# Query and key parts stored pair by pair, and eight stack loads of long rows for twelve of short rows

## The chip, the cores and the metric

The kernel runs on one core of one Trainium2 chip. The metric is the device time of one execution in microseconds (us). DRAM in this text is the device memory that the kernel's internal tensors `q_d` and `k_d` lie in; SBUF is the on-chip memory with 128 rows (partitions).

## The reference

Three layers over 32 batches, each with a 256 x 256 activation `x` (float32):

```python
x = x + tanh(g_xattn[0]) * L0_xattn(layernorm(x), ctx, ctx, mask)      # layer 0
x = x + tanh(g_ffn[0]) * L0_ffn(layernorm(x))                          # a recurrence over batches
x = x + tanh(g_xattn[1]) * L1_xattn(layernorm(x), ctx, ctx, prob, mask)  # layer 1
x = x + tanh(g_ffn[1]) * L1_ffn(layernorm(x))                          # layer 2
```

The two cross attentions have 16 heads of 16 dimensions, 256 queries and 120 keys from `ctx`. `L1_ffn` is a self attention (256 keys) beside a mixture of 8 experts. In all three layers the scores of a head are

```python
logits = einsum('bhqd,bhkd->bhqk', q, k) / sqrt(16)
```

with softmax over the keys.

## The kernel before, in words

Layer `L` runs as a software pipeline over the 32 batches (`steps`, L326): in one step batch `m` has its scores, probabilities and products, batch `n = m + 1` has its queries, keys and values made, batch `l = m - 1` is written out. All engines carry the same step body, ordered by hand, and meet at semaphores.

Scores are made with more precision than one product of the PE's rounded type (float32r) gives. A query is split into a high and a low part, and so is a key (`qhl`, `khl`; the high parts by ScalarE in `high`, L623, the low ones by VectorE in `low`, L827). Head pairs are handled together (`PAIRS` = 8, even and odd head of a pair by parity). For a pair, `q_stack` and `k_stack` hold 96 rows of SBUF: for each parity three blocks of 16 dimensions, high, high, low for queries and high, low, high for keys, so that one matmul over 96 rows adds the three products of parts. The keys of the other parity stay zero in `k_stack`.

The parts come out of TensorE with the feature in the row (128 rows, two halves), and the stacks need other rows. So the way goes through DRAM, on SyncE's queue (`body`, L429), for each batch:

- four stores, `store_parts` (L407): queries high, queries low, keys high, keys low, each when its part is ready; the DMA is L409. Query stores are of 1 KB rows, 256 KB each; key stores are of 480-byte rows (120 KB) in layers 0 and 1 and of 1 KB rows in layer 2;
- one wait for the landing of all four (`parts_stored`, L414) and one for the scores of two batches ago, then twelve loads, `load_stacks` (L412, the DMA is L421): six into `q_stack` of 128 KB, six into `k_stack` of 60 KB (128 KB in layer 2). Each load writes 16 rows of SBUF, with eight pieces of 1 KB (or 480 bytes) in each, one for each pair.

Behind the loads on the same queue stand the store of layer 1's `x2` (L439), of the layer's output (L427) and of the hidden state (L444). TensorE's first instruction of the next step (`tops`, L1218) waits for `stack_loaded`, that is for all twelve loads. `tops` makes the scores once with queries as rows, for VectorE's row maxima (`maximum`, L852); `stacked` (L1259) makes them again with keys as rows, for the exponentials. In layer 2 the shifts of the softmax are moved into four more rows of `q_stack` by a DMA on ScalarE's queue (`move_shifts`, L668, L671): 32 rows of SBUF to 4. GpSimd's queue loads activations, context and masks.

The semaphore of a DMA rises by 16 when it has landed.

Of the kernel before, what the change touches and what calls it, by code (L numbers as in the profile page):

```python
# [7 lines left out]
F32 = mybir.dt.float32  # L8
F32R = mybir.dt.float32r
# [67 lines left out]
def flamingo_block(nc, io, out, B):  # L77
    ctx = ExitStack()
    with ctx:
        def sb(name, shape, dt=F32):  # L80
            return ctx.enter_context(nc.sbuf_tensor(name, shape, dt))
# [9 lines left out]
        hx_d = nc.dram_tensor("hx_d", [B, S, D], F32, kind="Internal").ap()  # L91
        x2_d = nc.dram_tensor("x2_d", [B, S, D], F32, kind="Internal").ap()
        x3_d = nc.dram_tensor("x3_d", [B, S, D], F32, kind="Internal").ap()
        q_d = [nc.dram_tensor(f"q_d{L}", [B, 2, D, S], F32, kind="Internal").ap() for L in range(3)]
        k_d = [nc.dram_tensor(f"k_d{L}", [B, 2, D, S2 if L < 2 else S], F32, kind="Internal").ap() for L in range(3)]

# [61 lines left out]

        STACK = 3 * HD * 2
        SHIFTED = STACK + 4
        k_stack = sb("k_stack", [P, 2, PAIRS, 2, S], F32R)
        vx = sb("vx", [P, 2, 2, H, VW])
        mask_i = sb("mask_i", [P, QT, S2], I32)
        mask_ti = sb("mask_ti", [P, S], I32)
# [71 lines left out]
        prob_loaded = signal("prob_loaded", 0, 16, 0)  # L238
        res_loaded = signal("res_loaded", 16, 16, 16)
        parts_stored = signal("parts_stored", 64, 64, 64)  # L240
        stack_loaded = signal("stack_loaded", 192, 192, 192)
        y_stored = signal("y_stored", 16, 16, 16)
        hx_stored = signal("hx_stored", 16, 0, 0)
        x2_stored = signal("x2_stored", 0, 16, 0)
# [157 lines left out]
        @block.sync  # L402
        def _(sp):
            for dst, src in first:
                sp.dma_start(dst, src).then_inc(first_in, 16)

            def store_parts(L, n, part, hl, ready, dst, N):  # L407
                sp.wait_ge(ready.sem, ready.at(L, n))
                sp.dma_start(dst[n, part].rearrange("(m p) t -> p m t", p=P),  # L409
                             hl[:, part, :, 0:N].bitcast(F32)).then_inc(parts_stored.sem, 16)  # L410

            def load_stacks(L, slot, n):  # L412

                sp.wait_ge(parts_stored.sem, parts_stored.at(L, n))  # L414
                sp.wait_ge(scores_made.sem, scores_made.at(L, n - 2))
                for stack, src, order in ((q_stack, q_d[L], (0, 0, 1)), (k_stack, k_d[L], (0, 1, 0))):
                    for par in range(2):
                        for i, part in enumerate(order):
                            rows = slice((3 * par + i) * HD, (3 * par + i + 1) * HD)
                            dst = stack[rows, slot] if stack is q_stack else stack[rows, slot, :, par, 0:KN[L]]  # L420
                            sp.dma_start(dst.bitcast(F32),  # L421
                                         src[n, part].rearrange("(j a d) t -> a d j t", a=2, d=HD)[par])\
                              .then_inc(stack_loaded.sem, 16)

            def store_y(L, l):
                sp.wait_ge(y_ready.sem, y_ready.at(L, l))
                sp.dma_start(tokens([x1_d, x3_d, out][L][l]), y[:]).then_inc(y_stored.sem, 16)  # L427

            def body(L, slot, m, n, l, r, p):  # L429
                if n is not None:  # L430
                    for part, ready in ((0, qh_ready), (1, ql_ready)):
                        store_parts(L, n, part, qhl, ready, q_d[L], S)
                if n is not None:
                    for part, ready in ((0, kh_ready), (1, kl_ready)):
                        store_parts(L, n, part, khl, ready, k_d[L], KN[L])
                    load_stacks(L, 1 - slot, n)
                if L == 1 and p is not None:
                    sp.wait_ge(x2_ready.sem, x2_ready.at(1, p))
                    sp.dma_start(tokens(x2_d[p]), x2[:]).then_inc(x2_stored.sem, 16)  # L439
                if l is not None:  # L440
                    store_y(L, l)
                if r is not None:
                    sp.wait_ge(hx_ready.sem, hx_ready.at(0, r))
                    sp.dma_start(tokens(hx_d[r]), hx[:]).then_inc(hx_stored.sem, 16)  # L444

            for L in range(3):
                steps(sp, L, lambda slot, m, n, l, r, p, number: body(L, slot, m, n, l, r, p))

                sp.wait_ge(y_stored.sem, y_stored.at(L, B - 1))
                if L == 0:  # L450
                    sp.wait_ge(hx_stored.sem, hx_stored.at(0, B - 1))
                if L == 1:
                    sp.wait_ge(x2_stored.sem, x2_stored.at(1, B - 1))
                if L < 2:
                    layer_end(sp, L)
# [315 lines left out]
        def _(dve):  # L771
# [308 lines left out]
            for L in range(3):  # L1080
                if L == 2:
                    split_rounds(2)
                    dve.memset(b_exp[:].bitcast(F32), 0.0).then_inc(bias_split, 1)
                    dve.memset(comb_hl[:].bitcast(F32), 0.0).then_inc(bias_split, 1)
                    dve.wait_ge(bias_split, 2)
                    bias = stage[(len(numbered) - 1) % 2][:, BIAS:BIAS + D]
                    for i in range(3):
                        lanes = slice(32 * i, 32 * i + E)
                        dve.tensor_copy(b_exp[lanes, :], bias[lanes, :]).then_inc(bias_split, 1)
                    dve.wait_ge(bias_split, 5)  # L1090
                    lanes = slice(32, 32 + E)
                    dve.tensor_tensor(b_exp[lanes, :], bias[lanes, :], b_exp[lanes, :].bitcast(F32), ALU.subtract)                        .then_inc(bias_split, 1)
                    dve.wait_ge(bias_split, 6)
                steps(dve, L, lambda slot, m, n, l, r, p, number: body(L, slot, m, n, l, r, p, number))
                if L == 0:

                    dve.memset(k_stack[STACK:STACK + 2, :, :, 0, :].bitcast(F32), 1.0).then_inc(shift_rows_set, 1)
                    dve.memset(k_stack[STACK:SHIFTED, :, :, 1, :].bitcast(F32), 1.0).then_inc(shift_rows_set, 1)
                    dve.wait_ge(shift_rows_set, 2)
                    dve.memset(k_stack[STACK:STACK + 2, :, :, 1, :].bitcast(F32), 0.0).then_inc(shift_rows_set, 1)  # L1100

                    dve.wait_ge(later_in, 16 * len(later))
                    dve.wait_ge(cell_final, 1)
                    dve.tensor_tensor(cu[:], work[:, 0, :].rearrange("p (t d) -> p t d", t=QT),
                                      row["bo_f"][:].unsqueeze(1).to_broadcast([P, QT, D]), ALU.add)\
                        .then_inc(cu_ready, 1)

                    dve.memset(vx[:, :, :, :, HD:HD + 1], 0.0).then_inc(cu_ready, 1)
                    dve.wait_ge(cu_ready, 2)
                if L == 1:  # L1110
                    dve.memset(vx[:, :, :, :, HD:HD + 1], 1.0).then_inc(cu_ready, 1)
                    dve.wait_ge(cu_ready, 3)
                if L < 2:
                    layer_end(dve, L)

        @block.tensor
        def _(pe):
# [100 lines left out]
            def tops(L, slot, m, u):  # L1218
# [9 lines left out]
                if L < 2:  # L1228
                    t, jj = divmod(u, 4)
                    mm(score[:, u % 2, 0:4 * S2].rearrange("p (h k) -> p h k", h=4), identb[:],  # L1230
                       mask_q[:, t, :].unsqueeze(1).to_broadcast([P, 4, S2]), start=True, stop=False)
                    for a in range(2):
                        j = 2 * jj + a
                        ins = mm(score[:, u % 2, a * 2 * S2:(a + 1) * 2 * S2].rearrange("p (h k) -> p h k", h=2),
                                 q_stack[0:STACK, slot, j, t * P:(t + 1) * P], k_stack[0:STACK, slot, j, :, 0:S2],
                                 start=False, stop=True)
                else:
                    t, j = divmod(u, PAIRS)
                    ins = mm(score[:, u % 2, :], q_stack[0:STACK, slot, j, t * P:(t + 1) * P],
                             k_stack[0:STACK, slot, j].rearrange("p a k -> p (a k)"))  # L1240
                ins.then_inc(tops_made.sem, 1)

            def shifts(L, m, n):
# [15 lines left out]
            def stacked(L, slot, u):  # L1259

                kq = KQ[L]
                j, kt = unit(L, u)
                depth = SHIFTED if L == 2 else STACK
                for par in range(2):
                    ins = mm(score[0:kq, u % 2, par * S:(par + 1) * S],
                             k_stack[0:depth, slot, j, par, kt * P:kt * P + kq], q_stack[0:depth, slot, j, :],
                             start=par == 0, stop=L == 2)
                return ins

# [311 lines left out]
```

## Time and profile before

| what | us |
|---|---|
| median of 3 runs | 3095.12 (3090.06 to 3097.81) |
| profiled execution | 3094.41 |
| its span, first to last instruction | 3092.5 |
| TensorE busy | 2754.9 (89%) |
| VectorE busy | 2018.3 (65%) |
| ScalarE busy | 1267.6 (41%) |

Layer 0 ends near 1140 us of the span and layer 1 near 1940. In a view of the chain, a row is a start, a length and what the time went to; "PE score L1122 x6" is six matmuls into the score banks. "SPq" is SyncE's queue; a row of its timeline gives start, length and how many DMAs were issued in it, and a DMA's time to landing counts from its issue. In the view of DMA packets a packet is one contiguous piece, or the 4 bytes that tell of completion.

### The profile page before, as it was taken

Reading aid. Unit: us, or ns where it says so; the run is one execution under the profiler, and the core shown is the slowest. Engines: PE = TensorE matmul, PEld = TensorE weight load, DVE = VectorE, ACT = ScalarE, POOL = GpSimd, SP = SyncE. Lnnn points to the kernel's source line nnn. Section 1 sums busy time; section 2 is a strip of 40 time slices with the busy share of each in tenths; the row PEclk is TensorE's granted clock in tenths of the full one; section 3 lists DMA queues with packets and bytes.
Section 4 is the critical chain, followed back from the end, with each engine's and each line's share of the span. In section 5 each row is a group of like instructions: output and inputs, shape, how many; then the busy total and the mean of one; then the engine's idle time right before and its main releaser. Section 6 shows DMA issues by size and latency. Waiting matters only on the chain.

```text
span 3092.5 us, 63605 instructions
## 1 busy us (share of the span) xinstructions
PE 2754.9 (89%) x19784; PEld 2121.7 (69%) x19784; DVE 2018.3 (65%) x4484; ACT 1267.6 (41%) x2724; POOL 1038.5 (34%) x1176
## 2 busy tenths in 40 slices
PE   2899899899899866999999999499999999999998
PEld 2677787787777754776776776366766676666765
DVE  4666656656656635777777776466666666666665
ACT  1333333333333322343343343155555555555554
POOL 2233433433433334444444442122222222222221
PEclk8999999999999988999999999699999999999999
DMA  5554454554454406777778775455455545655562
GB/s 139 109 107 93 105 109 92 105 105 96 103 105 97 82 28 130 166 160 158 164 161 162 162 159 112 97 103 109 89 103 103 105 92 103 106 100 96 103 104 58
DMA packets 350829, 346.31 MB, mean 112 GB/s; under 512 B 119112, under 2 KB 328176, under 8 KB 350640
## 3 DMA queue, kind: packets, MB, share of 16 engines
q1 hardware_dynamic: 316528, 250.53, 44.7%
q0 software_dynamic: 30288, 92.08, 10.6%
q10 hardware_dynamic: 3952, 2.93, 0.4%
q8 instruction: 34, 0.56, 0.1%
q14 instruction: 27, 0.22, 0.0%
HBM read 219.56 MB, written 124.78 MB: 111 GB/s over the span
## 4 chain that ended last, share of the span: by engine, by line
PE 72%; DVE 13%; issue 8%; DMA 3%; ACT 2%; POOL 2%; SPq 1%; DVEq 0%; ACTq 0%; POOLq 0%
PE score L1122 25%; PE dense L1122 20%; PE work L1122 13%; PE o_ps L1122 10%; DVE top L856 6%; DVE qhl L831 2%; PE work L1134 2%; DMA k_stack<-k_d 1%; PE dense L1360 1%; SPq L421 1%; DVE score L883 1%; PE work L1252 1%; DVE xn L823 1%; ACT probs L652 1%; ACT att_n L718 1%
## 5 line engine op out<-in xcount | busy, mean ns | idle before, releaser
L652 ACT ACTIVATE probs<-score 120x512 f32<-120x512 f32 (+1 forms) x1024 | 601.6, 599 | 765.1 <-PE score L1122 756.3
L856 DVE TENSOR_REDUCE top<-score 128x4 f32<-128x480 f32 (+1 forms) x1024 | 660.7, 669 | 367.9 <-PE score L1122 359.4
L1122 PE MATMUL score<-k_stack,q_stack 96*128 96x240 f32 (+1 forms) x1536 | 485.3, 390 | 32.6 <-DVE top L856 20.7
L1122 PE MATMUL dense<-parts_w,turned_parts 128*128 128x512 f32 (+1 forms) x1920 | 490.6, 375 | 0.5 <-DVE att L905 0.5
L1122 PE MATMUL score<-q_stack,k_stack 96*120 96x256 f32 (+1 forms) x2048 | 442.8, 304 | 1.0 <-ACT shift_t L666 0.5
L1122 PEld LDWEIGHTS score<-q_stack,k_stack 96*120 96x120 f32 (+1 forms) x2048 | 318.6, 185 | 139.8 <-issue 78.6
L883 DVE TENSOR_SCALAR score<-score 120x512 f32<-120x512 f32 x256 | 175.5, 697 | 325.6 <-PE score L1122 325.5
L1122 PEld LDWEIGHTS score<-k_stack,q_stack 96*128 96x128 f32 x1536 | 298.0, 196 | 108.7 <-DVE top L856 63.7
L1122 PEld LDWEIGHTS dense<-parts_w,turned_parts 128*128 128x128 f32 x1920 | 325.2, 189 | 57.1 <-issue 13.0
L1122 PE MATMUL dense<-turned_parts,parts_w 128*128 128x256 f32 x2304 | 311.2, 285 | 7.5 <-POOL turned_parts L503 7.5
L1122 PE MATMUL score<-shift_t,sel 128*120 128x256 f32 x1024 | 300.2, 375 | 0.0
L1122 PEld LDWEIGHTS dense<-turned_parts,parts_w 128*128 128x128 f32 x2304 | 290.8, 190 | 9.9 <-issue 4.2
L1122 PE MATMUL score<-mask_q,identb 128*128 128x480 bf16 x512 | 195.1, 381 | 91.8 <-DVE top L856 62.6
L893 DVE TENSOR_TENSOR by_layer<-probs,prob_k 120x512 f32<-120x512 f32 x256 | 208.0, 827 | 104.9 <-ACT probs L652 103.4
L561 POOL TENSOR_TENSOR rstd<-var_eps,neg_half 128x2 f32<-128x2 f32 x96 | 80.6, 839 | 561.2 <-DVE var_eps L819 561.2
L1122 PE MATMUL o_ps<-probs,vx 128*32 128x256 f32 (+1 forms) x3072 | 245.4, 391 | 0.4
L1122 PE MATMUL score<-mask_k,identb 120*120 120x512 bf16 x512 | 199.3, 389 | 8.9 <-DVE score L883 6.4
L628 ACT ACTIVATE qhl<-work,col_bq 128x256 fp32r<-128x256 f32 x192 | 80.4, 470 | 294.3 <-PE work L1122 294.3
L1122 PEld LDWEIGHTS score<-shift_t,sel 128*120 128x120 f32 x1024 | 187.9, 184 | 17.7
L1122 PEld LDWEIGHTS score<-mask_q,identb 128*128 128x128 bf16 x512 | 49.7, 97 | 168.8 <-DVE top L856 103.4
L660 ACT ACTIVATE att_t<-o_ps 128x512 f32<-128x512 f32 x192 | 104.2, 594 | 89.9 <-PE o_ps L1122 89.9
L628 ACT ACTIVATE khl<-work,col_bk 128x120 fp32r<-128x120 f32 (+1 forms) x192 | 65.9, 394 | 165.8 <-PE work L1122 165.7
(168 smaller groups left out, 4396.8 us busy)
## 6 DMA issues: line engine op xcount, KB each, us to landing
q_stack<-q_d SPq DMA_DIRECT2D x576, 128.0 KB, 4.7
q_d<-qhl SPq DMA_DIRECT2D x192, 256.0 KB, 2.2
k_stack<-k_d SPq DMA_DIRECT2D x192, 128.0 KB, 7.6
k_stack<-k_d SPq DMA_DIRECT2D x384, 60.0 KB, 6.0
x_d<-y SPq DMA_DIRECT2D x64, 256.0 KB, 2.2
x_in<-x_d POOLq DMA_DIRECT2D x64, 256.0 KB, 4.9
x_res<-x_d POOLq DMA_DIRECT2D x64, 256.0 KB, 3.3
k_d<-khl SPq DMA_DIRECT2D x64, 256.0 KB, 2.1
```

What stands on the lines that cost most here:

```text
L421: sp.dma_start(dst.bitcast(F32), src[n, part].rearrange("(j a d) t -> a d j t", a=2, d=HD)[par])\
L561: pool.tensor_tensor(rstd[:], var_eps[:], neg_half[:], ALU.pow).then_inc(rstd_ready.sem, 1)
L628: act.activation(part[:, 0, k, 0:N], work[:, bk, k * S:k * S + N], ACT.Identity, bias=col[f"{b}{L}"][:, k:k + 1]).then_inc(ready.sem, 1)
L652: act.activation(probs[0:KQ[L], u % NPR, :], score[0:KQ[L], u % 2, :], ACT.Exp, scale=SCALE)\
L660: act.activation(att_t[:, 2 * g:2 * g + 2, :], o_ps[:, g, :], ACT.Copy).then_inc(att_t_ready.sem, 1)
L718: ins = act.activation(dst, dense[:, t, a * D:(a + 1) * D], ACT.Copy, scale=comb[:, slot, t, e:e + 1])
L831: dve.scalar_tensor_tensor(part[:, 1, k, 0:N], work[:, bk, k * S:k * S + N], col[f"{b}{L}"][:, k:k + 1], part[:, 0, k, 0:N].bitcast(F32), ...
L856: dve.tensor_reduce(top[:, t, heads * j:heads * (j + 1)], score[:, u % 2, 0:heads * keys].rearrange("p (h k) -> p h k", h=heads), AX.X, AL ...
L883: dve.tensor_scalar(score[0:S2, u % 2, :], score[0:S2, u % 2, :], CLIP, -CLIP, ALU.min, ALU.max).then_inc(clipped.sem, 1)
L893: dve.tensor_tensor(probs_g[0:S2, u % NPR, :].rearrange("p (a q) -> p a q", a=2), probs[0:S2, u % NPR, :].rearrange("p (a q) -> p a q", a= ...
L1122: return pe.matmul(dst, lhs, rhs, start=start, stop=stop, skip_group_check=True)
L1134: ins = pe.transpose(dst[:, k * S + t * P:k * S + (t + 1) * P], src[:, t, k * P:(k + 1) * P], ident[:])
```

## The change

In DRAM the parts of a batch get one row for each parity and dimension (`BOTH` = 32 rows), which holds all eight pairs one after the other: 8 KB, or 3.8 KB for 120 keys. The stores write into this order. The query stack gets blocks high, low, high (each of 32 rows, both parities together), and is loaded by two DMAs, of 64 and of 32 rows; the key stack gets blocks high, high, low and is loaded by six DMAs of 16 rows, one piece in each. `k_stack` is laid out as slot, parity, pair and key, with the pairs close together, and the matmuls and memsets that read or set it follow.

```diff
-        q_d = [nc.dram_tensor(f"q_d{L}", [B, 2, D, S], F32, kind="Internal").ap() for L in range(3)]
-        k_d = [nc.dram_tensor(f"k_d{L}", [B, 2, D, S2 if L < 2 else S], F32, kind="Internal").ap() for L in range(3)]
+        BOTH = 2 * HD
+        q_d = [nc.dram_tensor(f"q_d{L}", [B, 2, BOTH, PAIRS * S], F32, kind="Internal").ap() for L in range(3)]
+        k_d = [nc.dram_tensor(f"k_d{L}", [B, 2, BOTH, PAIRS * (S2 if L < 2 else S)], F32, kind="Internal").ap()
+               for L in range(3)]
...
-        k_stack = sb("k_stack", [P, 2, PAIRS, 2, S], F32R)
+        k_stack = sb("k_stack", [P, 2, 2, PAIRS * S], F32R)
...
-        stack_loaded = signal("stack_loaded", 192, 192, 192)
+        stack_loaded = signal("stack_loaded", 128, 128, 128)
...
             def store_parts(L, n, part, hl, ready, dst, N):
                 sp.wait_ge(ready.sem, ready.at(L, n))
-                sp.dma_start(dst[n, part].rearrange("(m p) t -> p m t", p=P),
+                sp.dma_start(dst[n, part].rearrange("r (m j t) -> j r m t", m=KT, t=N),
                              hl[:, part, :, 0:N].bitcast(F32)).then_inc(parts_stored.sem, 16)
 
             def load_stacks(L, slot, n):
 
                 sp.wait_ge(parts_stored.sem, parts_stored.at(L, n))
                 sp.wait_ge(scores_made.sem, scores_made.at(L, n - 2))
-                for stack, src, order in ((q_stack, q_d[L], (0, 0, 1)), (k_stack, k_d[L], (0, 1, 0))):
-                    for par in range(2):
-                        for i, part in enumerate(order):
-                            rows = slice((3 * par + i) * HD, (3 * par + i + 1) * HD)
-                            dst = stack[rows, slot] if stack is q_stack else stack[rows, slot, :, par, 0:KN[L]]
-                            sp.dma_start(dst.bitcast(F32),
-                                         src[n, part].rearrange("(j a d) t -> a d j t", a=2, d=HD)[par])\
-                              .then_inc(stack_loaded.sem, 16)
+                queries = q_stack[:, slot].rearrange("p j t -> p (j t)").bitcast(F32)
+                sp.dma_start(queries[0:2 * BOTH], q_d[L][n].rearrange("l r n -> (l r) n")).then_inc(stack_loaded.sem, 16)
+                sp.dma_start(queries[2 * BOTH:3 * BOTH], q_d[L][n, 0]).then_inc(stack_loaded.sem, 16)
+                for par in range(2):
+                    for i, part in enumerate((0, 0, 1)):
+                        at = BOTH * i + HD * par
+                        sp.dma_start(k_stack[at:at + HD, slot, par, 0:PAIRS * KN[L]].bitcast(F32),
+                                     k_d[L][n, part, HD * par:HD * (par + 1)]).then_inc(stack_loaded.sem, 16)
...
-                                 q_stack[0:STACK, slot, j, t * P:(t + 1) * P], k_stack[0:STACK, slot, j, :, 0:S2],
+                                 q_stack[0:STACK, slot, j, t * P:(t + 1) * P], k_stack[0:STACK, slot, :, j * S2:(j + 1) * S2],
                                  start=False, stop=True)
                 else:
                     t, j = divmod(u, PAIRS)
-                    ins = mm(score[:, u % 2, :], q_stack[0:STACK, slot, j, t * P:(t + 1) * P],
-                             k_stack[0:STACK, slot, j].rearrange("p a k -> p (a k)"))
+                    ins = mm(score[:, u % 2, :].rearrange("p (a k) -> p a k", a=2),
+                             q_stack[0:STACK, slot, j, t * P:(t + 1) * P], k_stack[0:STACK, slot, :, j * S:(j + 1) * S])
...
-                             k_stack[0:depth, slot, j, par, kt * P:kt * P + kq], q_stack[0:depth, slot, j, :],
+                             k_stack[0:depth, slot, par, j * KN[L] + kt * P:j * KN[L] + kt * P + kq], q_stack[0:depth, slot, j, :],
                              start=par == 0, stop=L == 2)
```

In the store the destination now runs over the pairs within a half (4), the 32 rows, the two halves and the tokens; the source still runs over 128 rows of SBUF. The three memsets of the rows above 96 between layers 0 and 1 set the same elements in the new order.

## Rows read from the trace of the kernel before

**Rows 1.** The page, the chain that ended last, by line.
```profile
PE score L1122 25%; PE dense L1122 20%; PE work L1122 13%; PE o_ps L1122 10%; DVE top L856 6%; DVE qhl L831 2%; PE work L1134 2%; DMA k_stack<-k_d 1%; PE dense L1360 1%; SPq L421 1%; DVE score L883 1%; PE work L1252 1%; DVE xn L823 1%; ACT probs L652 1%; ACT att_n L718 1%
```

**Rows 2.** The chain in order of time, first steps of the layers: start, length.
```profile
52.30 7.81 DMA k_stack<-k_d
...
1182.31 5.44 DMA k_stack<-k_d
...
1284.42 0.98 PE score L1122 x6
...
1983.63 9.35 DMA k_stack<-k_d
```

**Rows 3.** Timeline of SyncE's queue, one step of layer 1: start, length, DMAs issued.
```profile
1360.06 1.31 SPq L409 DMA_DIRECT2D q_d<-qhl  x2
...
1365.29 2.77 SPq L421 DMA_DIRECT2D q_stack<-q_d  x6
1368.15 2.80 SPq L421 DMA_DIRECT2D k_stack<-k_d  x6
```

**Rows 4.** The chain in layer 1, TensorE's first scores of two steps.
```profile
1353.83 0.98 PE score L1122 x6
...
1376.97 0.98 PE score L1122 x6
```

**Rows 5.** Time to landing in that step: its first q_stack load, its last k_stack load.
```profile
DMA to landing us min/median/max: 3.2/3.2/3.2
...
DMA to landing us min/median/max: 5.7/5.7/5.7
```

**Rows 6.** Stretches: a store alone, loads of layer 2, first loads; last DMA share, GB/s.
```profile
2310.86:2311.76 0.90, 0.90 (x8) 0.86 (x7) 0.90 (x3) 0.72 (x2) 0.00 (x0) 1.00 0.80 291
2321.50:2332.00 10.50, 10.50 (x81) 6.93 (x80) 7.32 (x24) 8.03 (x19) 2.55 (x4) 1.00 1.14 125
12.00:14.00 2.00, 0.00 (x0) 0.00 (x0) 2.00 (x1) 1.25 (x1) 0.00 (x0) 1.00 1.07 342
```

**Rows 7.** Timeline of SyncE's queue, one step of layer 2.
```profile
2309.97 2.09 SPq L409 DMA_DIRECT2D q_d<-qhl  x2
...
2319.39 2.79 SPq L421 DMA_DIRECT2D q_stack<-q_d  x6
2322.27 2.74 SPq L421 DMA_DIRECT2D k_stack<-k_d  x6
```

**Rows 8.** Time to landing of the last two k_stack loads of that step.
```profile
DMA to landing us min/median/max: 8.8/8.9/9.1
```

**Rows 9.** DMA packets in a stretch with the shift move alone, with one store alone.
```profile
DMA packets 36, 0.03 MB, mean 11 GB/s; under 512 B 4, under 2 KB 36, under 8 KB 36
...
DMA packets 272, 0.26 MB, mean 87 GB/s; under 512 B 16, under 2 KB 272, under 8 KB 272
```

**Rows 10.** DMA issues: KB each, median us to landing.
```profile
q_d<-qhl SPq DMA_DIRECT2D x192, 256.0 KB, 2.2
...
k_d<-khl SPq DMA_DIRECT2D x128, 120.0 KB, 1.9
```

**Rows 11.** Timeline of SyncE's queue, the first stores of layers 1 and 2.
```profile
1173.16 1.28 SPq L409 DMA_DIRECT2D q_d<-qhl  x2
...
1973.24 1.24 SPq L409 DMA_DIRECT2D q_d<-qhl  x2
```

**Rows 12.** The chain in layer 2, TensorE's first score of the next step.
```profile
2335.83 0.49 PE score L1122
```

**Rows 13.** Timeline of SyncE's queue, one step of layer 0.
```profile
557.17 2.80 SPq L421 DMA_DIRECT2D k_stack<-k_d  x6
```

**Rows 14.** The chain in layer 0, TensorE's first scores of the next step.
```profile
572.93 0.55 PE score L1122 x3
```

**Rows 15.** Timeline, layer 2: the shift move and the first matmul that uses it.
```profile
2180.91 0.65 ACTq L671 DMA_DIRECT2D q_stack<-shift_t  x1
...
2184.25 0.42 PEld L1122 LDWEIGHTS score<-q_stack,k_stack 100*128 100x128 f32 x2
```

More of the change, by code:

```diff
@@ L1095, in _ @@
                 if L == 0:
-                    dve.memset(k_stack[STACK:STACK + 2, :, :, 0, :].bitcast(F32), 1.0).then_inc(shift_rows_set, 1)
-                    dve.memset(k_stack[STACK:SHIFTED, :, :, 1, :].bitcast(F32), 1.0).then_inc(shift_rows_set, 1)
+                    dve.memset(k_stack[STACK:STACK + 2, :, 0].bitcast(F32), 1.0).then_inc(shift_rows_set, 1)
+                    dve.memset(k_stack[STACK:SHIFTED, :, 1].bitcast(F32), 1.0).then_inc(shift_rows_set, 1)
                     dve.wait_ge(shift_rows_set, 2)
-                    dve.memset(k_stack[STACK:STACK + 2, :, :, 1, :].bitcast(F32), 0.0).then_inc(shift_rows_set, 1)
+                    dve.memset(k_stack[STACK:STACK + 2, :, 1].bitcast(F32), 0.0).then_inc(shift_rows_set, 1)
                     dve.wait_ge(later_in, 16 * len(later))
```

## The prediction

> **What bounds the kernel now.** I read the chain that ended last, first by line and then in order of time, and then SyncE's queue against TensorE in each layer. Four groups of TensorE's matmuls make 68% of the chain, waiting for a `k_stack` load 1% [rows 1]: the loads that the change improves are on the path in few places. Those are the first step of each layer, where the chain ends in the landing of the last `k_stack` load [rows 2], and the next few steps of layer 1. Elsewhere the reader is to compare two times. In layer 1 the last load is issued 0.38 us before its group ends, at 1368.15 + 2.80 - 0.38 = 1370.57, and lands 5.7 us later, at 1376.3; TensorE begins the next step's scores at 1376.97 [rows 3 to 5]. That slack of 0.7 us is the number to keep in mind. TensorE's step is 1376.97 - 1353.83 = 23.14 us [rows 4], with no wait for a load in it.
>
> So an earlier load is worth little there, and a later one is soon paid for. The path to a landed stack has two halves, and the change touches both: four stores of parts to DRAM (L409), on whose landing SyncE waits (L415), then the loads (L421).
>
> **The loads.** Twelve DMAs become eight, at 0.477 us from issue to issue (six take 1368.15 - 1365.29 = 2.86 us [rows 3]): 1.9 us less issue time. The bytes are the same, 768 KB of q and 360 KB of k in layer 1; their rate is what counts. Loads into 16 rows of SBUF with pieces of 1 KB ran at 125 GB/s; early in the kernel, loads into all 128 rows, mostly weights in 1 KB pieces, ran at 342 GB/s [rows 6]. So it is the few rows written that limit the old loads, more than the short pieces. An old 128 KB load is 131 KB / 125 GB/s = 1.05 us, and the first, landing 3.2 us after issue [rows 5], has 2.15 us of fixed time. All twelve, 1365.29 to 1376.3, took 11.0 us, which leaves 11.0 - 2.15 - 6.3 = 2.55 us for k.
>
> The new q loads write 64 and 32 rows. No row shows that shape; the ends are 125 GB/s (6.3 us, no gain) and 342 GB/s (2.3 us). I take the middle, 233 GB/s: 3.4 us, a gain of 2.9. The new k loads still write 16 rows each: 2.55 us (1.1 at the fast end). The load of layer 1 becomes 2.15 + 3.4 + 2.55 = 8.1 us instead of 11.0; its ends are 5.6 (eight issues, then a landing of 2.3) and 11.0. In layer 2 k is as large as q, and the old load took from 2319.39 to 2322.27 + 2.74 - 0.38 + 9.1 = 2333.7 [rows 7, 8], 14.3 us; the same 2.9 off makes 11.4.
>
> The Trainium skill ("SBUF — State Buffer", section "Door 1: The DMA port swizzle") gives 104 GB/s for 16 partitions and 196 for 64, hardly more than for 32. By it q would take an estimated 4.0 us and the total would be near 3210 us. The trace agrees for 16 rows, with 125 GB/s; no run so far shows 64.
>
> **The stores.** Here I expect the loss. In DRAM a store now writes 128 outermost rows; in the new order it writes 4 outermost (the pair within a half), then 32 rows, 2 halves and the tokens, against 128 partitions on the SBUF side. An old store alone leaves 272 packets: 256 rows and 16 completions, one for each DMA engine that worked on it. One DMA of this kernel already has 4 outermost on one side: the move of the shifts (L671), into 4 partitions from 32. Alone it leaves 36 packets, 32 rows and 4 completions [rows 9]. So it ran on 4 engines, and I take it that each new store will: 64 rows an engine in place of 16, and the four stores of a step one behind the other on the same four engines.
>
> That row can be read otherwise, as the move is small as well as so shaped. The Trainium skill ("DMA: Bandwidth & Descriptors", section "Why a DMA increments its semaphore by 16 and not by 1") has the engine count as the largest up to 16 that divides the slowest dimension of both sides. By it the store gets 4 engines and the time is the one forecast; were size the cause, it would be the first rival's.
>
> Time of a row on its engine: 42 ns busy (0.90 us x 0.80 x 16 engines / 272 packets) to 53 ns (0.90 us / 17 packets) [rows 6, 9]; I take 48. A store of 480-byte rows lands 0.3 us sooner, 1.9 for 2.2 us [rows 10], over 16 rows an engine 19 ns each: 29 ns. The first row moves 0.9 us after the issue (2310.86 against 2309.97 [rows 6, 7]); 0.4 us from last row to landing is 2.2 - 0.9 - 0.9. In layer 1: 0.9 + 2 x 64 x 0.048 + 2 x 64 x 0.029 + 0.4 = 11.1 us from the first issue to the last landing, where SyncE now goes on after 1365.29 - 1360.06 = 5.2 us [rows 3]. Ends, at 42 and 53 ns: 9.7 and 12.4 us.
>
> **The sum.** Layer 1: 1360.06 + 11.1 + 0.15 (SyncE resumes) + 8.1 + 0.05 = 1379.46 against 1376.97, 2.49 us more. The next stores hang on that step's queries, which come 1360.06 - 1353.83 = 6.23 us after its start, so the step repeats at 25.63 us. 27 steps: +67.2. The four steps up to 1284.42 took 96.6 us from 1187.8 [rows 2] and become 102.5: +5.9. Its first load: 1173.16 + 11.1 + 0.15 + 8.1 = 1192.5 against 1182.31 + 5.44 = 1187.75 [rows 2, 11]: +4.8.
> Layer 2, all rows of 1 KB: 0.9 + 4 x 64 x 0.048 + 0.4 = 13.6 us, and 0.4 for the shift move's rows among them, 14.0. 2309.97 + 14.0 + 0.15 + 11.4 = 2335.5 against 2335.83 [rows 7, 12]: covered, by 0.3 us. Its first load: 1973.24 + 13.6 + 0.15 + 11.4 = 1998.4 against 1992.98 [rows 2, 11]: +5.4.
> Layer 0: the first load has the sizes of layer 1's, +4.8. Later its last load is issued at 557.17 + 2.80 - 0.38 = 559.6, lands some 6 us after and is used at 572.93 [rows 13, 14]: 7 us of cover for the 11.1 - 5.2 - 2.9 = 3 lost.
> Total 67.2 + 5.9 + 4.8 + 5.4 + 4.8 = 88 us on a profiled run of 3094.4 us (span 3092.5 and 1.9 around it), itself 0.7 below the median: 3183 us.
>
> **Costed at nothing.** Behind the longer wait on SyncE stand layer 1's x2 store, the output stores and the hidden-state stores; what reads them runs a step later. GpSimd's loads of x, masks and context share the four engines; layer 0 covers that with its 7 us, in layer 1 it would add to the loop. The shift move of layer 2, on the same four engines as the stores, was issued at 2180.91 and used at 2184.25 [rows 15], 3.34 us later, and nothing waited for it; eight rows of a store between its eight are 0.4 us. How much of the 3.34 is slack isn't seen; each 0.1 us beyond it would cost 3 us over layer 2. The matmuls read the same columns in two runs for one, and the memsets set as many elements as before.
>
> **The rivals.** (1) Faster: the stores keep 16 engines. Then the loads' gain is all there is: 2.9 us in each of three first steps, and the four steps of layer 1 fall from 96.6 to 4 x 23.14 = 92.6: 13 us, 3082 us. It decides where a store's completions are 16. For it: a store moves eight times the move's bytes. Against it: the move's 4.
> (2) No change: loads at 342 GB/s, stores at their low end. Then 6.23 + 9.7 + 0.15 + 5.6 + 0.05 = 21.7 us, below 23.14, and layer 1 keeps its step; the first steps lose about 1 us each and the next four gain 4: 3094 us. Against it: k still goes into 16 rows at a time.
> (3) Worse: rows of 53 ns and loads of 9 us, with GpSimd's loads between: 27.8 us a step, +141 us in layer 1, 20 in first steps, and in layer 2 15.7 + 12.3 us of path, 2.3 us beyond its cover in 31 steps: about 3330 us.
>
> **How the numbers follow.** My forecast, slower with 4 engines: 0.64. Its own range, from stores of 10.5 and loads of 7 us (23.9 us a step) to 11.8 and 8.5 (26.7 a step, and 1 us a step in layer 2), is 3120 to 3250. Rival 1: 0.17, rival 2: 0.12, rival 3: 0.07. About 0.3%, 9 us, is what a measurement can tell from no change. Of rival 1, 0.15 is faster by more; of rival 2, 0.03 is slower by more. So faster 0.15, same 0.11, slower 0.74. The range 3078 to 3250 leaves out rival 3 and half of rival 1.
>
> **What would show it.** Right: 260 packets for a store (256 and 4), stores landing later the further back they stand, 11 us from first store to first load in layer 1, its load in 8 us, its step near 25.6 with a wait for `k_stack` in each, layer 2's step unchanged. Wrong: 272 packets, or a step of 23.1 us in layer 1; the two landings say whether stores or loads were mis-sized.

## The result, and the profile after

The changed kernel takes 3500.8 us (median of four runs, 3495.27 to 3508.95) against 3095.2: a ratio of 1.1315, 95% interval 1.1286 to 1.1344. The forecast was 3183 us with a range up to 3250: the direction and the place were right, the size was not. The profiled execution took 3495.27 us, its span 3493.5.

The page of the changed kernel, the chain by line (the line numbers are two higher than before):

```profile
PE score L1124 24%; PE dense L1124 17%; PE work L1124 10%; PE o_ps L1124 8%; DMA k_stack<-k_d 6%; DMA q_stack<-shift_t 6%; DVE top L858 5%; DMA k_d<-khl 2%; SPq L424 2%; DVE qhl L833 2%; PE work L1136 2%; PE work L1254 1%; DVE xn L825 1%; SPq L420 1%; DVE score L885 1%
```

Against [rows 1], `k_stack` has grown from 1% to 6%, the landing of the stores (`k_d`) is on the chain with 2%, and there is an entry that the prediction had costed at nothing: `q_stack<-shift_t`, 6%. TensorE's waits of the changed kernel (total us, times, longest) name the same two DMAs:

```profile
PE score L1124 <- DMA k_stack<-k_d: 256.8, 36, 20.5
PE score L1124 <- DMA q_stack<-shift_t: 85.0, 31, 3.4
```

31 is the number of layer 2's steps with stores behind them. Where the time went is read from the first store of each layer, 1173.16 and 1973.24 before [rows 11], 1188.82 and 2238.75 after:

| stretch | before | after | more | predicted |
|---|---|---|---|---|
| start to layer 1's first store | 1173.2 | 1188.8 | 15.7 | 4.8 |
| to layer 2's first store | 800.1 | 1049.9 | 249.9 | 77.9 |
| to the end of the span | 1119.3 | 1254.8 | 135.5 | 5.4 |

The step of each layer, from the first store of its sixth step to that of its last (26 steps), was 33.0, 23.1 and 34.1 us and is 33.0, 31.0 and 38.1. Layer 0 loses only in its first steps.

**Layer 1.** The timeline of SyncE's queue in the changed kernel, one step of layer 1 and one of layer 2 (start, length, DMAs issued), beside [rows 3] and [rows 7]:

```profile
1593.52 1.52 SPq L411 DMA_DIRECT2D q_d<-qhl  x2
1595.87 4.56 SPq L411 DMA_DIRECT2D k_d<-khl  x2
1607.23 0.58 SPq L419 DMA_DIRECT2D q_stack<-q_d  x1
1607.90 0.52 SPq L420 DMA_DIRECT2D q_stack<-q_d  x1
1608.52 2.76 SPq L424 DMA_DIRECT2D k_stack<-k_d  x6
...
2584.55 2.29 SPq L411 DMA_DIRECT2D q_d<-qhl  x2
2588.88 3.37 SPq L411 DMA_DIRECT2D k_d<-khl  x2
2601.46 0.57 SPq L419 DMA_DIRECT2D q_stack<-q_d  x1
```

In layer 1 the first load is issued 1607.23 - 1593.52 = 13.7 us after the first store. The chain in order of time gives, after two pieces of layer 0's second step, the two ends of that step, beside [rows 4]:

```profile
78.73 9.83 DMA k_d<-khl
...
92.09 4.96 DMA k_stack<-k_d
...
1585.51 1.83 PE score L1124 x6
...
1610.97 5.05 DMA k_stack<-k_d
1616.13 1.83 PE score L1124 x6
```

So one step of layer 1, 30.6 us, is 8.0 us (start to first store) + 13.7 (stores) + 8.8 (first load issued to last landing, 1616.02) + 0.1. The same six score matmuls took 0.98 us in [rows 4] and take 1.83 here: TensorE begins the step slowly. Windows of the changed kernel (window; length, PE busy, granted clock, DMA share, GB/s) show why, and something of the stores too. The DMA share is the mean busy share of the core's 16 DMA engines, so four busy engines are 0.25:

```profile
1594.40:1596.40 2.00, 1.72 (x16) 1.00 0.18 18
1598.00:1600.00 2.00, 2.00 (x17) 1.00 0.27 96
1604.20:1606.60 2.40, 2.40 (x25) 1.00 0.18 41
1616.10:1618.00 1.90, 1.87 (x8) 0.50 0.92 299
1618.00:1620.00 2.00, 2.00 (x9) 0.50 0.08 24
1620.00:1622.00 2.00, 2.00 (x10) 0.72 0.00 0
1622.00:1624.00 2.00, 1.92 (x11) 1.00 0.00 0
```

After the wait for the load (6.2 us on average, 178.5 us in 29 steps) the granted clock is 0.50, the lower of the two levels (1.2 GHz), for more than 4 us, and only then 1.00. And the stores, in the first three rows, begin at 18 GB/s for 2 us before they run at 96, and end at 41 for 2.4 us.

**The stores' engines.** DMA packets of the changed kernel while four stores of layer 2 and a shift move run, beside [rows 9]:

```profile
DMA packets 1076, 1.08 MB, mean 62 GB/s; under 512 B 20, under 2 KB 1076, under 8 KB 1076
...
q1 hardware_dynamic: 1040, 1.05, 20.4%
q10 hardware_dynamic: 36, 0.03, 0.5%
```

SyncE's queue (q1) has 1040 packets for four stores: 260 each, 256 rows and 4 completions where [rows 9] had 16.

**Layer 2.** Timeline of the changed kernel, all engines: a shift move in the middle of layer 2 and that of the last step, behind which nothing is stored; in brackets the idle time before an instruction and what ended it:

```profile
2592.03 0.64 ACTq L673 DMA_DIRECT2D q_stack<-shift_t  x1
...
2599.11 0.47 PE L1124 MATMUL score<-q_stack,k_stack 100*128 100x256 f32 x2 [3.35 <-DMA q_stack<-shift_t]
...
3467.89 0.64 ACTq L673 DMA_DIRECT2D q_stack<-shift_t  x1
...
3470.79 0.30 PEld L1124 LDWEIGHTS score<-q_stack,k_stack 100*128 100x128 f32 x2 [0.30 <-DMA q_stack<-shift_t]
```

The same move is used 7.1 us after its issue when it runs beside the stores, and 2.9 us after it without them. Before, it was used 3.34 us after issue and nobody waited [rows 15].

Where the 7.1 us go is read from the DMA packets by queue (q1 is SyncE's, q10 ScalarE's; packets, MB, share of 16 engines). From 2592.00 to 2595.50, the first 3.5 us of the move issued at 2592.03, only the stores' packets go; the second view is of the half microsecond from 2596.00:

```profile
q1 hardware_dynamic: 294, 0.30, 26.4%
...
q1 hardware_dynamic: 21, 0.02, 17.7%
q10 hardware_dynamic: 16, 0.02, 9.2%
```

While the move's rows go, the stores' share falls and the sum stays near 27%: both are on the same engines. So the move does take turns with the stores once it has begun, but it begins 3.5 us after its issue; in the step without stores its first row goes between 1.0 and 1.5 us after it.

Behind the wait for the move the granted clock is lower, as in layer 1: up to 2595.76, where the wait begins, it was 1.00, and of two windows after it the first has 0.50:

```profile
2601.00:2603.00 2.00, 2.00 (x13) 0.50 0.22 45
2603.00:2605.00 2.00, 2.00 (x11) 0.71 0.99 233
```

### The profile page after: what moved, and what is told of

It is laid out like the page before. It is cut to its first block, busy times and chain, and to the rows that moved or that the text cites. A ratio compares the mean times of both kernels' runs of the same rounds, so it can differ in the third digit from the quotient of the medians.

```text
span 3493.5 us, 62785 instructions
## 1 busy us (share of the span) xinstructions
PE 2855.7 (82%) x19784; PEld 2202.1 (63%) x19784; DVE 2028.0 (58%) x4484; ACT 1274.5 (36%) x2724; POOL 1039.8 (30%) x1176
## 4 chain that ended last, share of the span: by engine, by line
PE 61%; DMA 15%; DVE 10%; issue 8%; SPq 4%; POOL 1%; ACT 1%; DVEq 0%; ACTq 0%; POOLq 0%
PE score L1124 24%; PE dense L1124 17%; PE work L1124 10%; PE o_ps L1124 8%; DMA k_stack<-k_d 6%; DMA q_stack<-shift_t 6%; DVE top L858 5%; DMA k_d<-khl 2%; SPq L424 2%; DVE qhl L833 2%; PE work L1136 2%; PE work L1254 1%; DVE xn L825 1%; SPq L420 1%; DVE score L885 1%
## 5 line engine op out<-in xcount | busy, mean ns | idle before, releaser
L1124 PE MATMUL score<-k_stack,q_stack 96*128 96x240 f32 (+1 forms) x1536 | 531.6, 426 | 39.9 <-DVE top L858 20.8
L1124 PE MATMUL score<-q_stack,k_stack 96*120 96x256 f32 (+1 forms) x2048 | 460.4, 314 | 86.1 <-DMA q_stack<-shift_t 85.0
L1124 PE MATMUL dense<-parts_w,turned_parts 128*128 128x512 f32 (+1 forms) x1920 | 509.9, 386 | 0.5 <-DVE att L907 0.5
L1124 PEld LDWEIGHTS score<-q_stack,k_stack 96*120 96x120 f32 (+1 forms) x2048 | 332.9, 194 | 239.5 <-issue 170.2
L1124 PE MATMUL score<-mask_q,identb 128*128 128x480 bf16 x512 | 226.2, 442 | 299.6 <-DMA k_stack<-k_d 241.1
L1124 PEld LDWEIGHTS score<-k_stack,q_stack 96*128 96x128 f32 x1536 | 335.2, 220 | 124.5 <-DVE top L858 63.6
L1124 PEld LDWEIGHTS dense<-parts_w,turned_parts 128*128 128x128 f32 x1920 | 338.3, 197 | 58.5 <-issue 13.0
L555 POOL TENSOR_SCALAR mask_q<-mask_i 128x240 bf16<-128x240 int32 x64 | 24.6, 385 | 512.8 <-PE score L1124 323.2
L683 ACT ACTIVATE xt<-work 128x512 f32<-128x512 f32 x64 | 38.2, 597 | 324.4 <-PE work L1136 324.4
```

Source lines behind the costliest of these rows:

```text
L683: act.activation(xt[:], work[:, 0, :], ACT.Copy).then_inc(xt_ready.sem, 1)
L1124: return pe.matmul(dst, lhs, rhs, start=start, stop=stop, skip_group_check=True)
```

## The experiments

All are told as ratios to the kernel before on the same chip (its medians there are 3093.1 to 3095.2 us, so times of different runs can be subtracted to some 2 us), and as steps of layer 1 and layer 2 taken as above (the changed kernel: 31.0 and 38.1 us; the kernel before: 23.1 and 34.1). The diffs are shortened: tests for the layer (`SPREAD` lists the layers with e1's order) and declarations are left out. Those of e5, e7 and e3 are against e1.

**e1_spread16: the same idea with 128 outermost pieces.** The order in DRAM becomes pair within the half, row, half, token, so that the store writes the DRAM side in 128 pieces of equal stride; the loads take four pieces of 2 KB in each row, and the matmuls read a pair at its new place. The queries are loaded by three DMAs of 32 rows.

```diff
-                sp.dma_start(dst[n, part].rearrange("r (m j t) -> j r m t", m=KT, t=N),
+                to = dst[n, part].rearrange("r n -> (r n)").rearrange("(p m t) -> p m t", p=P, m=KT)
+                sp.dma_start(to,
                              hl[:, part, :, 0:N].bitcast(F32)).then_inc(parts_stored.sem, 16)
...
-                sp.dma_start(queries[0:2 * BOTH], q_d[L][n].rearrange("l r n -> (l r) n")).then_inc(stack_loaded.sem, 16)
-                sp.dma_start(queries[2 * BOTH:3 * BOTH], q_d[L][n, 0]).then_inc(stack_loaded.sem, 16)
+                rows_of = lambda src, N: src.rearrange("r n -> (r n)").rearrange("(j r n) -> r j n", r=BOTH, n=KT * N)
+                for i, part in enumerate((0, 1, 0)):
+                    sp.dma_start(queries[BOTH * i:BOTH * (i + 1)].rearrange("p (j n) -> p j n", j=4),
+                                 rows_of(q_d[L][n, part], S)).then_inc(stack_loaded.sem, 16)
```

> The changed kernel with the order in DRAM turned to pair within half, row, half, token, so that a store's outermost dimension is 128 again (2 KB pieces) and its loads are nine: three of 32 rows for q, six of 16 rows for k, in pieces of 2 KB or 960 bytes. Theory A (the loss is the four engines of a store): 272-packet-like stores with 16 completions, landing near 2.2 us, step of layer 1 back at 23.1 us and of layer 2 at 34.1 us, total about 3082 us, slightly under the kernel before. Rival B (longer pieces in the loads cost by themselves, or the matmuls pay for the new k_stack layout): steps stay well above 23.1 and 34.1 us, total over 3150 us.

Measured: 3085.1 us, ratio 0.9969 (0.9958 to 0.998); steps 23.1 and 34.1. Its queue in layer 1:

```profile
1609.25 1.29 SPq L420 DMA_DIRECT2D q_d<-qhl  x2
1611.60 1.46 SPq L420 DMA_DIRECT2D k_d<-khl  x2
1614.84 1.31 SPq L430 DMA_DIRECT2D q_stack<-q_d  x3
```

From first store to first load it is 5.6 us. Everything that the changed kernel lost is back with the stores on 16 engines, and this version is 0.3%, some 9 us, below the kernel before.

**e5_spread4: e1 with a gap.** Between the four pair blocks of e1's order lie 256 unused numbers; nothing else differs, but the DRAM side now has 4 outermost pieces.

```diff
-                    to = dst[n, part].rearrange("r n -> (r n)").rearrange("(p m t) -> p m t", p=P, m=KT)
+                    to = dst[n, part].rearrange("(j x) -> j x", j=4)[:, 0:BOTH * KT * N]
```

> The run e1_spread16 with one alteration: a gap of 256 numbers between the four blocks of a part in DRAM, so that a store's outermost dimension is 4 instead of 128; pieces, bytes and loads are the same. Theory A (engine count): 4 completions a store, step of layer 1 near 31 us and of layer 2 near 38.5 us, total 3400 to 3520 us. Rival (what costs in the changed kernel is where its 1 KB pieces lie in DRAM, 4 KB apart): total within 1% of e1_spread16, about 3082 us.

Measured: 3522.1 us, ratio 1.1367 (1.1349 to 1.1384), 2 us above the range that I gave; steps 31.2 and 39.2; TensorE waits 92.4 us, 31 times, for the shift move. Bytes and loads are e1's, so the 437 us more than e1 come from the four outermost pieces, or from the gaps that make them; e7 has gaps too and tells the two apart.

**e7_spread8 and its control e8: eight blocks.** e7 has eight blocks of 16 rows with gaps; its query loads are of 16 rows. e8 is e1 with these loads and no gaps.

```diff
-                    to = dst[n, part].rearrange("r n -> (r n)").rearrange("(p m t) -> p m t", p=P, m=KT)
+                    to = dst[n, part].rearrange("(j x) -> j x", j=8)[:, 0:HD * KT * N]
```

> Pairs stored as in e1_spread16, but in eight blocks of 16 rows with a gap of 256 numbers between blocks, so that the store has 8 outermost pieces in DRAM; queries loaded by six DMAs of 16 rows. Theory (the outermost count of the DRAM side is the number of DMA engines, and rows queue on those engines): a store leaves 264 packets (256 and 8), 32 rows an engine; four stores of layer 1 take from first issue to last landing about 0.9 + 2 x 32 x 0.047 + 2 x 32 x 0.033 + 0.4 = 6.4 us plus half of the slow start seen with 4 engines, so 6.4 to 7.7; with a load of about 11 us the step of layer 1 stays between 23.2 and 25.5 us and the total between 3090 and 3170 us; the shift move of layer 2 is hardly late (below 0.5 us a step). Rival (any store that does not have 128 outermost falls to 4 engines, or gaps themselves make a store slow): near 3590 us, as e5_spread4 with the slower loads.

> e1_spread16 with its queries loaded by six DMAs of 16 rows; stores on 16 engines. Control for e7_spread8, and the loads' part alone. Theory: the loads then take about as long as in the kernel before (11 us in layer 1), the gain of e1_spread16 in first steps and in the first steps of layer 1 (13 us by my sum, 9.5 measured) goes, and the time is 3090 to 3098 us, ratio 0.999 to 1.001. Rival (long or regular pieces, not rows, gave e1_spread16 its gain): 3085 us, as e1_spread16.

Measured: e7 3233.7 us, ratio 1.0448 (1.0431 to 1.0466), above my 3090 to 3170 and far below the rival's 3590; e8 3092.6 us, ratio 1.000 (0.999 to 1.001). The four stores of layer 1 in their windows leave 784 packets on SyncE's queue in e5, 800 in e7 and 832 in e1, as the views of DMA packets have them in this order:

```profile
q1 hardware_dynamic: 784, 0.77, 21.2%
```

```profile
q1 hardware_dynamic: 800, 0.77, 36.0%
```

```profile
q1 hardware_dynamic: 832, 0.77, 38.9%
```

The rows are the same 768 (2 x 128 of 2 KB and 2 x 256 of 480 bytes), so 16, 32 and 64 completions: 4, 8 and 16 for each store. Gaps are in e5 and e7 alike, while the loss goes with the number of engines (a store with gaps on 16 engines was not run). The times from first store to first load follow, 12.9, 7.8 and 5.6 us, and the steps of layer 1, 31.2, 25.7 and 23.1. The Trainium skill ("DMA: Bandwidth & Descriptors", section "Why a DMA increments its semaphore by 16 and not by 1") has the count of engines as the largest number up to 16 that divides the slowest dimension of both sides; the three counts agree with it. e7 came out above what I expected at two places: layer 1's step is 25.7 us where I had 23.2 to 25.5, and layer 2's is 35.4, since the shift move still makes TensorE wait, 31.9 us in all and so a microsecond a step where I had written below 0.5. Windows of e7 at the start of its stores show the slow start again, 51 GB/s and then 176:

```profile
1372.50:1373.90 1.40, 1.27 (x12) 1.00 0.42 51
1374.00:1376.00 2.00, 1.90 (x10) 1.00 0.52 176
```

e8 tells what e1's gain is: with loads of 16 rows it is gone.

**e3 and e10: one layer at a time.** e1's order in layer 2 alone (e3, the diff shown), and in layer 1 alone (e10, with (1,)).

```diff
-        SPREAD = (0, 1, 2)
+        SPREAD = (2,)
```

> The order of e1_spread16 in layer 2 alone; layers 0 and 1 as in the changed kernel. If layer 2 loses its 4.4 us a step because the shift move stands behind the stores on the same four engines: step of layer 2 back at 34.1 us with no wait of TensorE for the shift move, 128 us off the changed kernel, about 3370 us, and layer 1 still at 31 us. Rival (layer 2 is slow because of something that layer 1 leaves, or because of the loads): layer 2 stays near 38.5 us and the total near 3500 us.

> The order of e1_spread16 (128 outermost, 16 engines) in layer 1 alone; layers 0 and 2 as in the changed kernel. Theory (layer 1 pays for its own stores, and layer 2 for the late shift move): layer 1's step is 23.1 us, layer 2's stays at 38.5 with its wait of about 3 us for the shift move, and the time is the changed kernel's 3500.8 less what layer 1 gained, 235 to 250 us: 3250 to 3266. With e3_spread16_in_layer2 the two parts make 3500.8 - 145 - 245, about 3110, and the rest to e1_spread16 is layer 0's. Rival (one common cause, for example the lower granted clock of the whole run, makes both layers slow): layer 2 would speed up as well, and the time fall below 3200.

Measured: e3 3355.3 us, ratio 1.0837 (1.082 to 1.0853), steps 30.9 and 34.1; e10 3242.1 us, ratio 1.0481 (1.0463 to 1.0498), steps 23.1 and 38.0. e3 comes out 15 us and e10 8 us below what I had written. e3's timeline has its move used without a wait, 3.57 us after its issue; e10's list of waits keeps the move's:

```profile
2787.24 0.64 ACTq L691 DMA_DIRECT2D q_stack<-shift_t  x1
...
2790.81 0.40 PE L1142 MATMUL score<-q_stack,k_stack 100*128 100x256 f32 x2
```

```profile
PE score L1142 <- DMA q_stack<-shift_t: 71.0, 31, 3.7
PE score L1142 <- DMA k_stack<-k_d: 52.0, 5, 19.8
```

So the layers pay separately: layer 1 about 259 us (3500.8 - 3242.1), layer 2 about 146, and what is left to e1, 3500.8 - 259 - 146 - 3085.1 = 11 us, is layer 0's by difference.

**e4_warm_layer1: no slow clock.** 32 matmuls on constants, into a score bank that is overwritten afterwards, stand ahead of the wait for the stack in layer 1.

```diff
+                    if L == 1:
+                        pe.wait_ge(probs_ready.sem, probs_ready.at(L, m - 1, NU[L] - 1))
+                        for _ in range(WARM):
+                            mm(score[:, 0, :].rearrange("p (a k) -> p a k", a=4), identb[:],
+                               identb[:].unsqueeze(1).to_broadcast([P, 4, P]))
                     pe.wait_ge(stack_loaded.sem, stack_loaded.at(L, m))
```

> The changed kernel with 32 needless 128x128x512 matmuls into the first score bank at the start of each step of layer 1, while TensorE would wait for the stack; their result is overwritten. If the 1.9 us by which the way from a step's start to its first store grew (6.2 to 8.1 us) comes from the granted clock having fallen in the wait: step of layer 1 near 29.1 us and a total near 3440 us, with the granted clock at 1.0 after the wait. Rival (that way grew because another engine is late): step of 31 us or longer, total 3500 us or more.

Measured: 3471.3 us, ratio 1.1215 (1.1197 to 1.1234); steps 29.9 and 38.2. About 30 us came back, half of what I expected. In a window of e4 from the first real scores to the first store of the step the clock is 1.00:

```profile
1609.90:1616.00 6.10, 5.67 (x34) 1.00 0.17 49
```

That way is 6.1 us here, as in the kernel before (6.23) and against 8.0 in the changed kernel: the clock is the cause of the longer way. The 1.9 us did not all come back because the added matmuls themselves end 0.9 us, on average over layer 1, after the load has landed; without that excess the step would be some 29 us, by estimate 29.9 - 0.9. The rest of layer 1's loss is the stores and the load.

**e2_query_loads_of_16_rows: what the wide loads bring.** The changed kernel with six query loads of 16 rows.

```diff
-                sp.dma_start(queries[0:2 * BOTH], q_d[L][n].rearrange("l r n -> (l r) n")).then_inc(stack_loaded.sem, 16)
-                sp.dma_start(queries[2 * BOTH:3 * BOTH], q_d[L][n, 0]).then_inc(stack_loaded.sem, 16)
+                for i, part in enumerate((0, 1, 0)):
+                    for par in range(2):
+                        at = BOTH * i + HD * par
+                        sp.dma_start(queries[at:at + HD], q_d[L][n, part, HD * par:HD * (par + 1)]).then_inc(stack_loaded.sem, 16)
```

> The changed kernel with its queries loaded by six DMAs of 16 rows (8 KB pieces, as changed) in place of two of 64 and 32 rows; keys as changed, twelve loads in all. Theory (the number of rows written sets the rate of a load): the query bytes take 768 KB at about 125 GB/s, 6.3 us, in place of 3.5, so layer 1's load takes 11.9 us in place of 9.1 and its step 33.7 in place of 30.9; with 31 steps and three first loads about +95 us, 3595 us, and more if layer 2's loads come onto the path. Rival (8 KB pieces make the loads fast, however many rows): the time stays within 20 us of the changed kernel's 3500.8 us and layer 1's load at 9 to 9.5 us.

Measured: 3647.6 us, ratio 1.1796 (1.1758 to 1.1833); steps 33.7 and 39.6. In its chain the load of layer 1 takes 1654.31 to 1659.93 + 6.31 = 1666.24, 11.9 us as expected:

```profile
1654.31 0.32 SPq L422
...
1659.93 6.31 DMA k_stack<-k_d
```

Pieces of 8 KB alone do not make a load fast. Nor is it the four further DMAs that the edit needs: from 1658 to 1663 the engines are busy (DMA share 0.85 to 1.05 in each microsecond) and move 124 to 161 GB/s, where in the changed kernel's load, from 1608.2 to 1611.2, they move 238 to 328 at a share of 1.03 to 1.14. That leaves the rows written by one load as the cause. It lost 50 us more than I wrote, most of it in layer 2, whose step is 1.5 us longer: its loads came onto the path there (after layer 2's first step TensorE waits for `k_stack` 19 times, 17.3 us in all, and in the changed kernel never). Layer 0's loads did too: 22 waits where the changed kernel has 3.

**e13_shift_move_from_gpsimd: another queue for the move.** In the changed kernel, layer 2's shift move is issued by GpSimd, and no longer by ScalarE.

```diff
                 pool.tensor_tensor(acc[slot][0], acc[slot][0], ebias, ALU.add).then_inc(exp_summed.sem, 1)
+                pool.wait_ge(shift_t_ready.sem, shift_t_ready.at(2, m))
+                pool.sem_inc(passed, 1)
+                pool.dma_start(q_stack[STACK:SHIFTED, slot].bitcast(F32), shift_t[0:2 * H, :].bitcast(F32))\
+                    .then_inc(shift_moved.sem, 16)
```

> The changed kernel with the shift move of layer 2 issued from GpSimd's queue, behind its first sum of the experts, in place of ScalarE's. Theory (the move is late since its four rows' engines are the four that the stores keep busy, whatever queue it comes from): if it still lands on those four engines, layer 2 keeps its step of 38.5 us and its wait of about 3 us, 3490 to 3520 us; if another queue gives it other engines, the wait goes and the time falls by up to 100 us, to about 3400. Rival (the wait comes from ScalarE's queue, for example from its issue being late behind ScalarE's work): the wait goes although the engines are the same.

Measured: 3535.7 us, ratio 1.1411 (1.1378 to 1.1444), 16 us above the range for a wait that stays; layer 2's step is 39.5 us. The wait stays, 102.6 us; here is its row, and then the move's times to landing over layer 2 from the view of that tile:

```profile
PE score L1127 <- DMA q_stack<-shift_t: 102.6, 32, 4.4
```

```profile
DMA to landing us min/median/max: 2.9/5.9/7.1
```

So the wait is not ScalarE's queue; the rival falls. The least value, 2.9 us, is again the last step's, where no store runs. GpSimd also issues the move later: in the step around 2606 at 2606.86, 0.75 us after its data are ready at 2606.11, where ScalarE took 0.03 in the step shown above.

The theory, that the move is late since it shares the stores' four engines whatever queue it comes from, does not hold in full. The packets from 2650.90 to 2651.30, beside a move issued at 2648.10 (q0 is GpSimd's queue):

```profile
q1 hardware_dynamic: 36, 0.04, 27.5%
q0 software_dynamic: 9, 0.02, 22.6%
```

Here the stores keep their share and the move's rows come on top, so they run on engines that the stores leave idle; and still this move lands 5.9 us after its issue. In the one issued at 2606.86 the sum stays at 28% or below, and it lands after 7.1 us. From this queue a move leaves 48 packets in place of 36, so 16 completions with its 32 rows in place of 4, and some of them may wait on the stores' engines. That is not shown: what holds up a move whose rows run elsewhere stays open.

## Why the prediction was wrong, step by step

- **Four engines for each store: right.** 260 packets, 4 completions. e1, e7 and e5 show it as cause, by 16, 8 and 4 completions.
- **Time of a store's row: right; the chain of stores: mis-sized.** The steady rate of 96 GB/s on four engines is 24 GB/s each, 43 ns for 1 KB, where I took 48 (my lower end was 42). But the first load comes 13.7 us after the first store in place of 11.25, since the stores are slow at both ends. They begin at 18 GB/s: 2 us at that rate in place of 96 lose about 1.6 us. In their last 2.4 us the DMA share is 0.18 in place of 0.27, which loses about 0.8 (an estimate by these shares). The sum is not closed by that, as rows of 43 ns should also have won back some 0.6 us. I priced the first rows by those of a store on 16 engines, which start at once [rows 6]. Why a store on few engines starts slowly was not settled; it does so with pieces of 1 KB and of 2 KB (in e5 23 GB/s, then 102), on 4 and on 8 engines (e7).
- **The load: the sign and the query part right, the sum 0.7 us short.** It is 8.8 us in the step above, against 8.1. Six 16-row loads cost 3.1 us more (e2, 11.9 us), about the gain of 2.9 that the prediction gave to 64 and 32 rows. The estimate from the Trainium skill ("SBUF — State Buffer", section "Door 1: The DMA port swizzle") was a gain of 6.3 - 4.0 = 2.3 us for the same bytes: the run goes with the trace's middle. The prediction said that the trace agrees with the Trainium skill's 104 GB/s for 16 partitions; the trace's 125 is a fifth more. What is over the 8.1 us, I put down to GpSimd's loads of 256 KB that now run beside it: GpSimd's queue moves 0.92 MB from 1607.2 to 1617.0, and before it moved 0.52 from 1365.2 to 1377.0. That this costs the 0.7 us was argued and not tried.
- **The way from the step's start to its first store: wrong.** I kept 6.23 us. After the wait for the load TensorE's clock is at 0.50 when the step begins, and the way is 8.0 us. A wait on the bottleneck engine was thus paid for twice, and e4 shows the second part by taking it away.
- **Together in layer 1:** 6.23 + 11.25 + 8.1 + 0.05 = 25.6 us predicted, 8.0 + 13.7 + 8.8 + 0.1 = 30.6 measured in the step shown and 31.0 on average, over a step of 23.1. Errors of a tenth to three tenths in three terms tripled the loss, 7.9 us a step for 2.5, because the loss is a small difference of large sums.
- **The shift move, costed at nothing: wrong, and the largest single miss.** The prediction had it on the same four engines, said that its slack was not seen and priced each 0.1 us beyond it at 3 us; but it gave the move 0.4 us of delay, as if its eight rows took turns with the stores' from the start. They begin only behind 294 packets of the stores, and the move is used 3.7 us later (7.1 against 3.34 [rows 15]). Its slack was about 3.34 - 2.90 = 0.4 us, an estimate by the step that has no stores. Layer 2's step is 4.0 us longer, 124 us over 31 steps. Of it 2.7 us are the wait itself (85.0 / 31); the other 1.3 go with the lower clock behind the wait, which was read from windows and not tried by a run in this layer. With layer 2's stores on 16 engines (e3) all of it is gone.
- **Layer 2's loads covered: right** behind the first step (from 2400 on TensorE waits for the shift move 28 times and for `k_stack` never), but only just: e2's slower loads put them on the path.
- **Layer 0 covered: right in the steady step** (33.0 us), short in the first ones: 15.7 us lost against 4.8, since there the steps up to the third wait for stores and loads too (the two pieces of the chain at 78.73 and 92.09), and I had counted the first alone.
- **The rivals.** The first, 16 engines, is what e1 is: 3085 us against its 3082. The second fell with the stores. The third had the right kind of error (longer stores and loads, more of layer 2), though not by its rows of 53 ns, and too small a chance, 0.07; even its 3330 is too low: no rival had the clock or the move.

## What to carry to other kernels

Before a layout in DRAM is changed for the loads' sake, look at the stores' side: count the outermost pieces of both sides, or read the completions among a DMA's packets, and find an order that keeps 16 engines (here pair, row, half, token, with 2 KB pieces for the loads, gave the gain that was looked for). List every small DMA that runs at the same time as a transfer that becomes longer, with its slack: here it was late by 3.7 us, and not by the 0.4 us of the rows between its own. Where a wait appears on TensorE, price the step behind it at the lower clock as well; here waits of about 6 and 3 us both had a stretch at 0.50 behind them.

## What the runs showed that I had not expected

- A store on four engines moves 18 GB/s in its first 2 us and 96 after; on eight, 51 and 176. On 16 engines a store ran at 291 GB/s over its whole length [rows 6].
- A DMA of 32 KB from another queue, issued while such stores run, is used 7.1 us after issue in place of 2.9; 3.5 us of that pass before its first row. From GpSimd's queue it was late even where its rows ran on other engines (5.9 us to landing).
- Issuing takes longer behind a backlog: two key stores of layer 1 take SyncE 4.56 us to issue in the changed kernel and 1.46 in e1. That it cost nothing here, as the landing is waited for anyway, is argued and not tried.
